# A selective scan's product with C: one VectorE instruction over two PSUM banks, or one per bank

### Which function is being tuned?

```python
def step(h, inp):
    dt_l, B_l, C_l, u_l = inp
    dA = jnp.exp(dt_l[:, :, None] * A)
    h = dA * h + (dt_l * u_l)[:, :, None] * B_l[:, None, :]
    y = jnp.einsum('bds,bs->bd', h, C_l)
    return (h, y)
...
_, ys = jax.lax.scan(step, h0, xs)
y = jnp.moveaxis(ys, 0, 1) + xc * Dp
y = y * jax.nn.silu(z)
return y @ out_w.T
```

### What was edited?

The con of a step becomes two instructions, one for each bank, each with a signal of its own. Con j waits for the scan of bank j alone, and the exp of bank j of step K + 2 waits for con j of step K alone. All counts of the semaphore `hc_done` double accordingly. In the scheduler's table con is two jobs of 0.56 us where it was one of 1.07 us. Two kinds of edges are added there that keep the attention's "aexp" and "mask" jobs in their own order. As the scheduler is run anew with this table, the order of other instructions may differ too.

```diff
 for j in range(NSH):
-    add(("exp", K, j), "act", 0.58, K - 0.98 + 0.3 * j, K >= 2 and ("con", K - 2) or None,
+    add(("exp", K, j), "act", 0.58, K - 0.98 + 0.3 * j, K >= 2 and ("con", K - 2, j) or None,
...
-add(("con", K), "dve", 1.07, K + 0.8, ("scan", K, 1), u and g == 0 and ("cl", u) or None, K and ("con", K - 1) or None,
-    K >= NHC and ("add", (K - NHC) // QUAD) or None)
+for j in range(NSH):
+    add(("con", K, j), "dve", 0.56, K + 0.8 + 0.05 * j, ("scan", K, j), u and g == 0 and ("cl", u) or None,
+        ("con", K, 0) if j else K and ("con", K - 1, 1) or None,
+        K >= NHC and ("add", (K - NHC) // QUAD) or None)
...
-add(("aexp", p), "act", 0.115 + 0.00098 * (e - a), d + 0.6, ("score", 4 * p + 3), k and ("sum", k - 1) or None)
+add(("aexp", p), "act", 0.115 + 0.00098 * (e - a), d + 0.6, ("score", 4 * p + 3), k and ("sum", k - 1) or None, p and ("aexp", p - 1) or None)
 if diags[p]:
-    add(("mask", p), "pool", 0.46, d + 0.7, ("aexp", p))
+    earlier_ = [o for o in range(p) if diags[o]]
+    add(("mask", p), "pool", 0.46, d + 0.7, ("aexp", p), earlier_ and ("mask", earlier_[-1]) or None)
...
 if K >= 2:
-    act.wait_ge(hc_done, K - 1)
+    act.wait_ge(hc_done, NSH * (K - 2) + j + 1)
 act.activation(ps[:, DA_BANK + K % 2 * NSH + j, 0:w], RR[:, K // 2 % 2, 0, g % 2, 0:w], ACT.Exp,
...
-            pe.wait_ge(hc_done, QUAD * (b + 1))
+            pe.wait_ge(hc_done, NSH * QUAD * (b + 1))
...
 if what == "con":
-    K = key[1]
+    _, K, j = key
     u, g = divmod(K, NG)
     c, d, w = unit(u)
-    dve.wait_ge(scan_done, NSH * (K + 1))
-    if g == 0 and u >= 1:
+    dve.wait_ge(scan_done, NSH * K + j + 1)
+    if g == 0 and u >= 1 and j == 0:
         dve.wait_ge(ld_c[u % 2], 16 * NSH * ((u + 1) // 2))
-    if K >= NHC:
+    if K >= NHC and j == 0:
         dve.wait_ge(y_sum, (K - NHC) // QUAD + 1)
-    dve.tensor_tensor(HC[:, K % NHC, :, 0:w], ps[:, DA_BANK + K % 2 * NSH:DA_BANK + K % 2 * NSH + NSH, 0:w], CR[:, u % 2, :, 0:w],
+    dve.tensor_tensor(HC[:, K % NHC, j, 0:w], ps[:, DA_BANK + K % 2 * NSH + j, 0:w], CR[:, u % 2, j, 0:w],
                       ALU.mult).then_inc(hc_done, 1)
```

More of the change, by code:

```diff
@@ L514, in plan @@
                             half = r % (HALF // QUAD) == 0
-                            add(("add", b), "pe", 1.8 + 0.95 * half, QUAD * b + 3.8, ("con", QUAD * b + QUAD - 1),
+                            add(("add", b), "pe", 1.8 + 0.95 * half, QUAD * b + 3.8, ("con", QUAD * b + QUAD - 1, 1),
                                 half and b and ("gate", (b - 1) // (HALF // QUAD)) or None, b and ("add", b - 1) or None)
@@ L546, in plan @@
                     add(("cp2", u), "act", 0.55, at + 6.83, ("cp1", u), old and ("dt1", u - 1, 1) or None, old and ("bs", u - 1) or None)
-                    add(("bs", u), "sp", 1.5, at + 7.5, ("cp2", u), not first and u >= 2 and ("con", NG * (u - 2)) or None)
+                    add(("bs", u), "sp", 1.5, at + 7.5, ("cp2", u), not first and u >= 2 and ("con", NG * (u - 2), 0) or None)
                     add(("bl", u), "sp", 3.0, at + 10.64, ("bs", u), not first and u >= 2 and ("dbu", NG * (u - 1) - 1) or None)
-                    add(("cl", u), "sp", 3.0, at + 13, ("bl", u), not first and u >= 2 and ("con", NG * (u - 1) - 1) or None)
+                    add(("cl", u), "sp", 3.0, at + 13, ("bl", u), not first and u >= 2 and ("con", NG * (u - 1) - 1, 1) or None)
                     add(("l", u), "act", 3.0, at + 9, ("e", u, 1))
@@ L717, in _ @@
                             if not first and u >= 2:
-                                sp.wait_ge(hc_done, NG * (u - 2) + 1)
+                                sp.wait_ge(hc_done, NSH * NG * (u - 2) + 1)
                             sp.dma_start(hand_bc[u % 2, :, 0:w], CP[RANK:CPN, 0:w]).then_inc(st_bc, 16)
@@ L724, in _ @@
                             if not first and u >= 2:
-                                sp.wait_ge(dbu_done if what == "bl" else hc_done, NG * (u - 1))
+                                sp.wait_ge(dbu_done if what == "bl" else hc_done, (1 if what == "bl" else NSH) * NG * (u - 1))
                             for j in range(NSH):
```

### Where does the old version spend its time?

How to read it: one execution, slowest core, us unless ns; L and a number is a source line. 1 busy time by engine, 2 the same in 40 slices (tenths; PEclk the granted TensorE clock), 3 DMA queues, 4 the chain that set the end, 5 groups by cost and what they waited for, 6 DMA issues and landing times. The chain is left out here.

```text
span 13782.1 us, 195826 instructions
## 1 busy us (share of the span) xinstructions
PE 10755.5 (78%) x60204; PEld 4764.8 (35%) x60204; DVE 11830.1 (86%) x15542; ACT 11440.1 (83%) x21393; POOL 9726.7 (71%) x6199
## 2 busy tenths in 40 slices
PE   4778877777877777877777787877777887777786
PEld 1333333333333333333333333333333333333333
DVE  7888888888888989888898888888888888888983
ACT  4888888888888888888888888888888888888886
POOL 5777777777777777777777777776777777777773
PEclk7888888888888888888888888888888888888887
DMA  4555555555555555555555555555555555555552
GB/s 139 155 156 156 155 157 160 156 157 156 158 155 157 156 157 158 159 159 156 156 163 157 156 160 152 161 157 154 160 158 157 158 155 158 159 155 159 159 158 76
DMA packets 1470477, 2133.85 MB, mean 155 GB/s; under 512 B 85556, under 2 KB 1447917, under 8 KB 1469295
## 3 DMA queue, kind: packets, MB, share of 16 engines
q1 hardware_dynamic: 1469294, 2120.00, 51.3%
HBM read 1898.05 MB, written 221.65 MB: 154 GB/s over the span
## 5 line engine op out<-in xcount | busy, mean ns | idle before, releaser
L835 POOL TENSOR_TENSOR DBU<-RR,BR 128x924 f32<-128x924 f32 (+1 forms) x3072 | 6699.8, 2186 | 3099.8 <-DVE ps L1221 2309.6
L1221 DVE TENSOR_TENSOR_SCAN ps<-ps,DBU 128x484 f32<-128x484 f32 (+1 forms) x6144 | 6717.9, 1128 | 917.5 <-ACT ps L892 519.4
L950 ACT ACTIVATE THS<-GR,FC 128x512 f32<-128x512 f32 (+6 forms) x10752 | 5758.9, 598 | 237.3 <-PE ps L1084 220.0
L892 ACT ACTIVATE ps<-RR,aneg 128x484 f32<-128x484 f32 (+1 forms) x6144 | 3803.7, 642 | 956.9 <-DVE HC L1231 747.7
L1084 PE MATMUL ps<-THS,w2b 128*32 128x512 f32 (+8 forms) x21504 | 2655.5, 568 | 1201.0 <-ACT THS L950 1019.1
L1231 DVE TENSOR_TENSOR HC<-ps,CR 128x924 f32<-128x924 f32 (+1 forms) x3072 | 3478.2, 1133 | 112.0 <-PE ps L1036 27.7
L1036 PE MATMUL ps<-HC,sel 128*32 128x484 f32 (+1 forms) x12288 | 1700.9, 676 | 424.7 <-DVE HC L1231 424.2
L1048 PE MATMUL ps<-XP,w_conv 128*128 128x462 f32 (+1 forms) x3088 | 1416.1, 602 | 60.9 <-PEq L1376 30.6
L1084 PEld LDWEIGHTS ps<-THS,w2b 128*32 128x32 f32 x21504 | 569.3, 117 | 2535.8 <-ACT THS L950 1588.0
L843 POOL TENSOR_TENSOR PR<-PR,X3T 128x1024 f32<-128x1024 f32 x352 | 831.8, 2363 | 211.5 <-DMA PR<-hand_g 209.9
L1036 PEld LDWEIGHTS ps<-HC,sel 128*32 128x32 f32 x12288 | 423.7, 125 | 1590.2 <-issue 935.4
(11 more groups left out here) (130 smaller groups left out, 10390.6 us busy)
## 6 DMA issues: line engine op xcount, KB each, us to landing
RR<-hand SPq DMA_DIRECT2D x4096, 231.0 KB
RR<-hand SPq DMA_DIRECT2D x2056, 242.0 KB
PR<-hand_g SPq DMA_DIRECT2D x352, 512.0 KB, 6.7
BR<-hand_bc SPq DMA_DIRECT2D x256, 231.0 KB
CR<-hand_bc SPq DMA_DIRECT2D x256, 231.0 KB
hand<-DT SPq DMA_DIRECT2D x128, 462.0 KB, 5.3
hand<-SP SPq DMA_DIRECT2D x128, 462.0 KB, 5.9
BR<-hand_bc SPq DMA_DIRECT2D x130, 242.0 KB
```

Of the source, the lines that this page charges most:

```text
L835: pool.tensor_tensor(DBU[:, K % 2, :, 0:w], RR[:, K // 2 % 2, 1, g % 2, 0:w].unsqueeze(1).broadcast_to([P, NSH, w]), BR[:, u % 2, :, 0:w], ...
L892: act.activation(ps[:, DA_BANK + K % 2 * NSH + j, 0:w], RR[:, K // 2 % 2, 0, g % 2, 0:w], ACT.Exp, scale=aneg[:, d, HALF * hb + 2 * t + pa ...
L950: act.activation(THS[:, t % RING, 0:width(p, q)], GR[:, start_of(p, q):edges(p)[1]], ACT.Tanh, bias=FC[:, 16 * kt + 4 * q + r:16 * kt + 4 ...
L1221: dve.tensor_tensor_scan(a, a, DBU[:, K % 2, j, 0:w], 0.0, ALU.mult, ALU.add).then_inc(scan_done, 1)
```

### How long did it take before?

| | |
|---|---|
| median of 3 runs | 13813.96 us (13797.54 to 13827.68) |
| profiled execution | 13783.84 us, span 13782.1 us |
| mean granted TensorE clock | 0.842 of full speed |
| VectorE busy | 11830.1 us, 86%, 15542 instructions |
| ScalarE busy | 11440.1 us, 83%, 21393 instructions |
| TensorE matmul busy | 10755.5 us, 78% |
| GpSimd busy | 9726.7 us, 71% |

### Did it help?

New time over old: 1.0151, so slower.

The kernel with the product made by halves takes 13993.57 us (median of four runs, 13986.48 to 14059.33) against 13816.68 us for the kernel before, a ratio of 1.0151 with an interval of 1.0133 to 1.017. It is slower by 1.5%, where 1.3% faster was forecast. The profiled execution has a span of 13987.7 us at a mean granted TensorE clock of 0.850, no lower than the 0.842 of before.

The account below looks back on a forecast made before the run. The prediction took VectorE and its handshake with ScalarE to bound the kernel. From 13814 us it took 125 us for VectorE's shorter step and 60 us for ScalarE's earlier release: about 13630 us, range 13430 to 13830 us.

Parts of the forecast that it names:

- the sum that priced the order at nothing: Whole kernel: 13814 - 125 - 60, about 13630 us, with no amount for the newly run scheduler's order.
- two gains: VectorE's shorter step, counted at 125 us, and ScalarE's exps released sooner, 60 us.
- the strongest other side: New scheduler order stalls ScalarE and TensorE more, 0.05 us a step, a gain lost: about 13960 us; slower 0.12.
- VectorE's cycle: VectorE from product to product: 3.12 us instead of 3.20 us, some 245 us over 3072 steps if all counted.
- the term of 125 us: VectorE's shorter step: half of some 245 us counted, the rest lost where VectorE is idle anyway.
- The early release: ScalarE's exp of bank 0 of step K + 2 released some 0.5 us sooner, cutting ScalarE's and the scans' waits: 60 us.

### Why was the prediction wrong?

The prediction was 13630 us, faster with a chance of 0.80. The measured 13993.57 us are 1.5% slower than before. A job below is one entry of the scheduler's table, and the order is the sequence of jobs that the scheduler fixes for each engine.

- **The main cause is the new fixed order of all engines, not the split.** The diff edits the scheduler's table as well as the instruction, and the scheduler's result is what every engine executes. The four combinations were all run. Old order with the whole product: 13791 us in that set of runs. Old order with the halves: 13744 us, ratio 0.9967 (0.9955 to 0.9979). New order with the whole product: 14136 us, ratio 1.0254 (1.0237 to 1.0271). New order with the halves, the kernel after: ratio 1.0151 (1.0133 to 1.017). So the order costs 2.5% with the old instruction and 1.9% with the new one (1.0151 / 0.9967 = 1.0185), and the halves gain 0.3% and 1.0% (1.0151 / 1.0254 = 0.990).

- **The step that failed is the sum that priced the order at nothing.** The prediction added two gains, and had the rescheduling only in its sentence on the strongest other side, 13960 us, with a chance of 0.12 for slower. That sentence named the cause that came true, a new fixed order, and its chance was far too low. Its size was near by luck: the 0.05 us for a step came from no row (3072 of them on 13814 us are 13968 us). It expected ScalarE and TensorE to stall more. TensorE did, 1346.1 us against 1201.0 us ahead of the attention's score products. ScalarE's wait for the product fell from 747.7 to 697.2 us. That the order is this touchy could only be measured: with one assumed duration in the table changed from 1.07 to 1.12 us, and not one instruction changed, the kernel took 13906 us, 0.8% more.

- **VectorE's cycle was read rightly and its worth was not.** The prediction worked out that a step would take VectorE 3.12 us instead of 3.20 us. The timeline shows 3.12 us. It took this for all 3072 steps, 245 us, and let half of it count, 125 us. With the halves in the old order, but ScalarE released as late as before, the kernel took 13801.81 us, ratio 1.0007 (0.9998 to 1.0017): the term of 125 us measured nothing within 0.2%. So even with the order kept, both terms together gave 47 us where 185 us were put down. VectorE saved about 110 us there (36 us of busy time, 74 us of idle time ahead of the product), and the idle time before the scans grew by 51 us. The gain exists only where a product follows its own second scan directly, 155 of 192 steps in the old order. Elsewhere a pair of halves costs a little more than the whole, 1.09 us against 1.02 us. And VectorE, busy for 86% of the span, does not bound the kernel alone: in the kernel before, the scans wait 519.4 us for ScalarE and 392.6 us for GpSimd.

- **The early release measured what it was put at, in part by luck.** The exps of a bank may start when that bank's half is done; this was put at 60 us, which no sum gave, and measured 58 us: the halves in the old order took 13743.83 us with it and 13801.81 us without. ScalarE's wait for the product fell from 697.6 to 517.1 us between these two kernels. In the new order the halves are worth more, 142 us; ScalarE waits 1024.6 us for the whole product there and 697.2 us for the halves.

- **Where in the order the time goes is settled in part.** Two places looked like the cause and carry little. The block of small VectorE instructions that computes the routing's gates now mostly stood behind the scan whose end starts GpSimd's 2.2 us product, and one of its small instructions ran to the end of that product, 93 of 96 times, 144.6 us in sum against 45.8 us. With the block in front of that scan the sum was 50.4 us, and the kernel at 13961.56 us only 32 us faster (47 us by the ratios), with overlapping intervals. The turn of the loop, from the first scan of an iteration's last step to the first scan of the next iteration, took 25.8 us against 20.9 us, with 22 of ScalarE's tanh instructions left instead of 12. With the old order for the last 16 steps on top of that the turn was 21.7 us again, and the kernel 13961.17 us, no faster: the steps before the turn became 3.9 us longer, with ScalarE busy 59.2 of 63.9 us in them. The rest is about 1.5% against the halves in the old order (1.0118 / 0.9967 = 1.0152). Averaged over fourteen iterations, 8.5 of the 12.5 us that the kernel after loses in an iteration lie in the last 32 of 192 steps. ScalarE falls behind in the first eight of these, busy 23.2 of 40.5 us where it was busy 28.9 of 38.5 us before. Which misplaced jobs cause that was not isolated, and the cause of this rest stays open.

### What carries over to other kernels?

Where a program derives its instruction order from a table of assumed durations, a change to the table is two changes. Price them apart: issue the new instruction in the old order first, and take the new order only if it is faster by itself; here the first would have been 0.3% faster and the two together were 1.5% slower.

A shorter cycle on the busiest engine can be worth nothing where that engine also waits for others. Here 110 us of VectorE time were worth none, and an earlier signal to ScalarE, the engine it exchanges work with, was worth 58 us.

A gap at the end of a loop's iteration may only show work that an engine could not fit in before. Look at how busy that engine is in the stretches ahead of the gap before taking the gap for the loss, and average over the iterations: the slowest iteration of the kernel after, taken alone, put 10 us more into its first 160 steps, where the average puts 4.1 us more.

### What did the runs show of the hardware?

- Two VectorE instructions that do not depend on each other start closer than their records say: a half recorded at 0.64 us is followed by the next start after 0.55 us, a scan recorded at 1.12 us after 1.02 us. One that waits for the instruction just before it starts 0.03 us behind the end of its record. So a direct dependence costs about 0.13 us, and one unrelated instruction between the two hides it. The Trainium skill, "VectorE: DVE Perf Modes", section "The DRAIN you can't avoid", states that a semaphore after each of eight copies cost nothing; here a wait on the instruction just before costs the 0.13 us, and for these instructions the measurement decides.
- A VectorE scalar_tensor_tensor over 24 columns with both inputs in SBUF took 0.18 us alone and 2.05 us when it started 0.13 us behind a GpSimd product of 2.14 us. Of such long ones in the kernel after, 93 of 93 started while a GpSimd instruction ran, and ended within 0.06 us of its end.
